# Layer 0 of a two-layer model: an order of joins and masks, and a weight of signs in two passes

## The chip, the cores and the metric

One core of a Trainium2 chip runs the whole program. The metric is the time of one execution on the device in microseconds (us). TensorE (PE in the rows) multiplies, VectorE (DVE), ScalarE (ACT) and GpSimd (POOL) do elementwise work, SyncE (SP) issues most DMA transfers. Engines run side by side and wait for one another by semaphores, which the program sets by hand.

## What is computed

Layer 0 is an attention block and a feed-forward block on the same normed input, both added to x; layer 1 (a convolution block and a mixture of experts) follows and is not touched by the change. Cut to what matters here:

```python
xn = layernorm(x)                                  # x: 32 x 256 x 128
q = rope(xn @ Wq.T)                                # 16 heads of 64
k, v = rope(xn @ Wk.T), xn @ Wv.T                  # 4 heads, each for 4 heads of q
mask = where(t >= s, exp(-slope[h] * (t - s)), 0)  # linear attention with decay
attn = ((q @ k.T) * mask) @ v                      # per head
out  = attn @ Wo.T

def binarize(w):                                   # rows of w
    return mean(abs(w), axis=1) * sign(w)
h   = gelu(xn @ binarize(w1).T + b1)               # w1: 512 x 128
ffn = h @ binarize(w2).T + b2
x   = x + out + ffn
```

The reference writes the attention in chunks of 128 with a carried state, which is the same sum. Rope multiplies by a cosine and adds the rows turned by half a head times a sine.

## The kernel before, in words

**Setup** (`setup_block`). VectorE computes the signs of w1 and w2 and the mean magnitude of each row (`alpha`), multiplies the two and adds and subtracts w as the reference does, TensorE transposes the result, and ScalarE copies it to `bw1T` and `bw2T`. SyncE meanwhile issues all loads, x among them. Each block ends when all its engines have.

**Layer 0** (`layer0_block`). A loop over 32 batches of 256 tokens, two of them written out for each turn of the loop, so that buffers alternate. Work of three batches is interleaved in each round: the current one (`cur`: scores, masks, values), the one before (`prev`: output products, second norm) and the next (`nxt`: first norm, projections, rope). Each engine has its own instructions in an order fixed by hand in its `body`, and runs them in that order. I call one pass through `body` a round.

For a batch there are five items of projected rows: k and the queries q0 to q3 (a quarter of the heads each). An item goes like this: TensorE projects it into `bank_q` (`project`, `queries`); ScalarE copies it to `head_rows` (`copy_item`, L628), once the item before the last has been joined; SyncE turns the half-heads with four DMAs into `head_turned` (`turn`, L387); VectorE multiplies the copy by the cosine (`cosine`, L741) and then, in `join`, the turned rows by the sine (L748) and adds the two (L751). TensorE's `scores` (L509) multiply q by k into the two banks `bank_s0` and `bank_s1`, one for each pair of heads; VectorE's `mask` (L737) multiplies each bank by the decay into `probs`; TensorE's `values` (L521) multiply these by v. `mask_ready` counts masks, two for each quarter.

Single products of weights and activations in fp32r are split in a high and a low part of each operand, and `product` (L486 to L488) takes three matmuls: high by high, high by low, low by high. The first layer of the feed-forward (`first_layer`) uses it on `bw1T`, with four column blocks of 128 hidden rows. ScalarE's Gelu (L668) reads its banks and adds `b1`.

Further steps that the prediction speaks of: `moments` (L724, L728) are the statistics of a norm; x with the output sums is added at L783; POOL finishes the norm with small instructions and adds at L462 (b2) and L474 (the second normed rows); L801 is the low half of turned rows for layer 1; the router's logits are multiplied by TensorE (L555) and scaled by VectorE (L764) out of bank `bank_m0`, which the second layer of the feed-forward (`second_layer`, L529) then overwrites, so it waits for `lg_ready`; the attention's output product (L534) adds to the same bank. The names `bank_m` in the rows stand for both of `bank_m0` and `bank_m1`.

Of the kernel before, what the change touches and what calls it, by code (L numbers as in the profile page):

```python
# [25 lines left out]
P = 128  # L26
# [59 lines left out]
def layer0_loads(ctx, nc, d, w):  # L86

    def sb(name, shape, dt=F32):
        return ctx.enter_context(nc.sbuf_tensor(name, shape, dt))


    w["oT"] = [sb(f"attn_outT{i}", [P, PAIRS, S]) for i in range(2)]
    flat = [o[:].rearrange("p k t -> p (k t)") for o in w["oT"]]
    wq = flat[0][:, 0:PAIRS * P].rearrange("p (k n) -> p k n", k=PAIRS)
    at = PAIRS * P
    wk = flat[0][:, at:at + KT * P].rearrange("p (k n) -> p k n", k=KT)
    at += KT * P
    wv = flat[0][:, at:at + NKV * HD]
    at += NKV * HD
    w["bw1T"] = flat[0][:, at:at + HID]  # L100
    w["wtap"] = flat[1][:, 0:TAPS * CH].rearrange("p (k h) -> p k h", k=TAPS)
    w["win"] = flat[1][:, TAPS * CH:(TAPS + 1) * CH]
    wqh, wkh, wvh = sb("wq_high", [P, PAIRS, P], F32R), sb("wk_high", [P, KT, P], F32R), sb("wv_high", [P, NKV * HD], F32R)
    wql, wkl, wvl = sb("wq_low", [P, PAIRS, P], F32R), sb("wk_low", [P, KT, P], F32R), sb("wv_low", [P, NKV * HD], F32R)
    wo = sb("woT", [P, PAIRS, D])
    rope_c, rope_s = sb("rope_cos", [P, S]), sb("rope_sin", [P, S])
    decay = sb("decay", [P, PAIRS, 2, SCW])
    b1, b2 = sb("b1_cols", [P, HB]), sb("b2_rows", [P, D])
    gate = sb("gateT", [P, E])
    rmsw = sb("rms_w", [P, 1])  # L110
    ident = sb("ident", [P, P])
    flip = sb("flip", [P, P])
    rownum = sb("row_numbers", [P, TILES])
    w["layer0"] = (wq, wqh, wql, wk, wkh, wkl, wv, wvh, wvl, wo, rope_c, rope_s, decay, b1, b2, gate, rmsw, ident, flip, rownum)
    w["x1"] = sb("x1", [P, TILES, D])
    w["s_weights"], w["s_x"] = (ctx.enter_context(nc.semaphore(n)) for n in ("s_weights", "s_x_loaded"))
    w["s_taps"] = ctx.enter_context(nc.semaphore("s_tap_loads"))
    w["tap_loads"] = [(w["win"], d["W_inT"][:, 0:CH]),
                      (flat[1][:, 0:TAPS * CH], d["conv_wT"].rearrange("k h -> (k h)").partition_broadcast(P)),
                      (w["conv_b"][:], d["conv_b"].partition_broadcast(2)), (w["pick"][:], d["pick_half"])]  # L120
    w["layer0_loads"] = [(wq, d["wq"]), (wk, d["wk"]), (wv, d["wv"]), (wo[:], d["wo"]),
             (rope_c[:], d["rope_c"]), (rope_s[:], d["rope_s"]),
             (decay[:], d["decay"]), (b1[:], d["ffn_b1"]),
             (b2[:], d["ffn_b2"].partition_broadcast(P)),
             (gate[:], d["gateT"]), (rmsw[:], d["rms_w"]),
             (ident[:], d["ident"]), (flip[:], d["flip"]), (rownum[:], d["row_numbers"])]


def setup_block(nc, d, w):

    with ExitStack() as ctx:
# [6 lines left out]
        w1 = sb("w1_rows", [P, HB, D])  # L138
        w2 = sb("w2_rows", [P, HID])
        ta, tb = sb("sign_pos", [P, HID]), sb("sign_neg", [P, HID])  # L140
        alpha = sb("alpha", [P, HB + 1])
        bw = sb("bw_rows", [P, 2, HID])
        ident = sb("ident_setup", [P, P])
        s4, aim, cre, cim = w["s4"], w["a_imag"], w["c_re"], w["c_im"]
# [48 lines left out]
        def _(act):  # L193
# [6 lines left out]
            nc.scalar.activation(s4[:, 7, :], s4[:, 5, :], ACT.Sin).then_inc(s_sin, 1)  # L200
            nc.scalar.activation(s4[:, 8, :], s4[:, 6, :], ACT.Sin).then_inc(s_sin, 1)
            act.wait_ge(s_turn, 1)
            nc.scalar.activation(w["bw1T"], pt[0][:], ACT.Copy).then_inc(s_cp, 1)
            act.wait_ge(s_turn, 2)
            nc.scalar.activation(w["bw2T"][:], pt[1][:], ACT.Copy).then_inc(s_cp, 1)

# [1 line left out]
        def _(dve):  # L208
# [11 lines left out]
            for m, src in ((0, w1[:].rearrange("p c d -> p (c d)")), (1, w2[:])):  # L220
                step(v.tensor_scalar(ta[:], src, 0.0, None, ALU.is_gt))
                step(v.tensor_scalar(tb[:], src, 0.0, None, ALU.is_lt))
                step(v.tensor_tensor(ta[:], ta[:], tb[:], ALU.subtract))
                for c in range(HB):
                    a = alpha[:, c:c + 1] if m == 0 else alpha[:, HB:HB + 1]
                    q = slice(c * P, (c + 1) * P)
                    step(v.scalar_tensor_tensor(tb[:, q], ta[:, q], a, src[:, q], ALU.mult, ALU.subtract))
                v.tensor_tensor(bw[:, m, :], tb[:], src, ALU.add).then_inc(s_bw, 1)
                dve.wait_ge(s_bw, m + 1)


# [51 lines left out]
def layer0_block(nc, d, w):  # L283
    with ExitStack() as ctx:
# [8 lines left out]

        x1, logits = w["x1"], w["logits"]
        wq, wqh, wql, wk, wkh, wkl, wv, wvh, wvl, wo, rope_c, rope_s, decay, b1, b2, gate, rmsw, ident, flip, rownum = w["layer0"]
        bw1h, bw1l = w["bw1h"], w["bw1l"]
        loads, s_w, s_x = w["layer0_loads"], w["s_weights"], w["s_x"]
        mhalf = sb("minus_half", [P, TPS])
        zero = sb("zero_rows", [P, 4, ROW])
# [179 lines left out]
        def _(pe):  # L479
# [21 lines left out]
            def scores(b, u, par):  # L501
                n = QUARTERS * b + u
                pe.wait_ge(item_ready, q_item(b, u) + 1)
                reach(pe, mask_ready, 2 * n)
                for j in range(2):
                    for c in range(TPS):
                        for h in range(2):
                            r = slice(h * HD, (h + 1) * HD)
                            last = t.matmul(bank_s[j][:, h, c * S:c * S + S - c * P], kf[par][r, u // 2, c * P:(c + 1) * P],  # L509
                                            qs[u][r, j, c * P:S], start=True, stop=True)  # L510
                    last.then_inc(s_done, 1)
# [25 lines left out]
            def first_layer(bank, half, par):  # L537
                for c in range(2):
                    rows = slice((2 * half + c) * P, (2 * half + c + 1) * P)
                    last = product(bank[:, c * S:(c + 1) * S], bw1h[:, rows], bw1l[:, rows], xnTh[par][:], xnTl[par][:])  # L540
                last.then_inc(f_done, 1)

            def body(b, par, cur, prev, nxt, old):
# [77 lines left out]
        def _(act):  # L621
# [12 lines left out]
            def body(b, par, cur, prev, nxt, old):  # L634
# [28 lines left out]
                if cur:  # L663
                    for half in range(2):
                        act.wait_ge(f_done, 2 * b + half + 1)
                        for c in range(2):
                            k = 2 * half + c
                            last = a.activation(gh[:, k, :], (m1, m0)[half][:, c * S:(c + 1) * S], ACT.Gelu, bias=b1[:, k:k + 1])  # L668
                        last.then_inc(gh_ready, 1)
                if prev:  # L670
                    act.wait_ge(rs2, b)
# [36 lines left out]
        def _(dve):  # L708
            v = nc.vector
            dve.wait_ge(s_w, 16 * len(loads))  # L710

            parts = ((wk, wkh, wkl), (wv, wvh, wvl), (wq, wqh, wql), (w["bw1T"], bw1h, bw1l))
            for whole, high, low in parts:
                v.tensor_copy(high[:], whole).then_inc(s_split, 1)
            for i, (whole, high, low) in enumerate(parts):
# [12 lines left out]
                    last = v.bn_aggr(mv[:, n, c, :], st[:, n, c, :])  # L728
                last.then_inc(ready, 1)

            def mask(b, u):
                n = QUARTERS * b + u
                for j in range(2):
                    dve.wait_ge(s_done, 2 * n + j + 1)
                    if j == 0:
                        reach(dve, av_done, n - 1)
# [16 lines left out]
            def body(b, par, cur, prev, nxt, old):  # L753
# [37 lines left out]

                    join(k_item(b + 1), slot_of(nb, 0), kf[nb], landed(b + 1, nb, 0))
                if cur:
                    mask(b, 3)
                if nxt:
                    join(q_item(b + 1, 0), slot_of(nb, 1), qs[0], landed(b + 1, nb, 1))
                    cosine(q_item(b + 1, 1), slot_of(nb, 2), qs[1])
                if prev:
                    dve.wait_ge(backh_ready, b)
# [723 lines left out]
def build_program(nc, d):  # L1523
    with ExitStack() as ctx:
# [12 lines left out]
             "conv_b": sb("conv_b_row", [2, CH]), "pick": sb("pick_half", [2, 2])}  # L1537
        w["x2T_all"] = w["h_rows"][:].rearrange("p t e -> p (t e)")[:, 0:B * S].rearrange("p (b t) -> p b t", b=B)
        with ExitStack() as first:
            w["bw1h"] = first.enter_context(nc.sbuf_tensor("bw1T_high", [P, HID], F32R))  # L1540
            w["bw1l"] = first.enter_context(nc.sbuf_tensor("bw1T_low", [P, HID], F32R))
            w["bw2T"] = first.enter_context(nc.sbuf_tensor("bw2T", [P, HID], F32))
            layer0_loads(first, nc, d, w)
            setup_block(nc, d, w)
# [71 lines left out]
```

## Time and profile before

| | us |
|---|---|
| median of three runs | 1624.4 |
| lowest and highest | 1622.38, 1625.57 |
| the profiled execution's own time | 1623.25 |
| its span, first to last instruction | 1621.3 |
| busy PE, DVE, ACT, POOL | 1464.4, 1008.3, 635.3, 469.7 |

Layer 0's loop takes the first 22 of 40 slices of the span, up to about 864 us. TensorE's granted clock is 0.982 of full speed over the span. A row of a timeline gives the start of a group, how long it took, the engine, the line in the code, the operation, what is written <- what is read, how many there are, and in brackets the idle time of the engine before it with what ended it. A group with x2 is two instructions one after the other. The record of one instruction can overlap that of the next on the same engine by a little.

### The profile page before, as it was taken

How to read it: one execution, taken by the hardware profiler on the slowest of the kernel's cores; microseconds unless marked ns; L12 is line 12 of the kernel's file. 1: busy time of each engine (PE TensorE's matmuls, PEld its weight loads, DVE VectorE, ACT ScalarE, POOL GpSimd, SP SyncE). 2: the span in 40 equal slices, each digit the busy share in tenths (PEclk: the TensorE clock that was granted, in tenths of full speed). 3: DMA queues.
4: the chain of work that ended last, by engine and by line, in shares of the span. 5: the costliest groups of instructions: out<-in, count | busy, mean ns of one | idle time of the engine just before them, and what ended most of it. 6: DMA issues, size and time to landing. Idle time of an engine off the chain costs nothing. (4 is left out here: it accounts for less than half of the span.)

```text
span 1621.3 us, 39869 instructions
## 1 busy us (share of the span) xinstructions
PE 1464.4 (90%) x12452; PEld 1282.6 (79%) x12453; DVE 1008.3 (62%) x2288; ACT 635.3 (39%) x1413; POOL 469.7 (29%) x708
## 2 busy tenths in 40 slices
PE   0699999999999999999996999766699999999898
PEld 0588888888888888888885788644599999999787
DVE  5488787887878878788783489322244444444355
ACT  1244344443444434444342223211244444444365
POOL 2112121222212222122121067672133333333332
PEclk9999999999999999999998899899799999999999
DMA  8123332323323233232332433999611111111176
GB/s 258 41 71 78 89 91 73 88 75 88 92 73 88 75 88 91 74 88 75 88 91 80 142 113 118 314 361 303 182 49 47 48 47 46 49 46 49 36 240 177
DMA packets 180979, 175.13 MB, mean 108 GB/s; under 512 B 25687, under 2 KB 155482, under 8 KB 180698
## 3 DMA queue, kind: packets, MB, share of 16 engines
q1 hardware_dynamic: 156474, 142.80, 31.0%
q0 software_dynamic: 8448, 17.58, 3.0%
q10 hardware_dynamic: 16016, 14.23, 2.8%
q8 instruction: 23, 0.38, 0.1%
q14 instruction: 18, 0.15, 0.0%
HBM read 84.45 MB, written 48.12 MB: 82 GB/s over the span
## 5 line engine op out<-in xcount | busy, mean ns | idle before, releaser
L737 DVE TENSOR_TENSOR probs<-bank_s,decay 128x768 f32<-128x768 f32 x256 | 233.0, 951 | 7.2 <-PE bank_s L509 6.5
L509 PE MATMUL bank_s<-q_roped,k_roped 64*128 64x256 f32 (+1 forms) x2048 | 204.8, 340 | 14.5 <-DVE q_roped L751 14.5
L1359 POOL DMA_INDIRECT scratch_shares<-slot_result,slot_home x136 | 130.2, 957 | 297.4 <-DVE slot_home L1335 292.5
L509 PEld LDWEIGHTS bank_s<-q_roped,k_roped 64*128 64x128 f32 x2048 | 168.8, 189 | 46.3 <-issue 21.5
L521 PE MATMUL bank_av<-probs,v_rows 128*64 128x256 f32 (+1 forms) x2048 | 195.8, 334 | 0.2 <-ACT attn_outT L632 0.2
L632 ACT ACTIVATE attn_outT<-bank_av 128x512 f32<-128x512 f32 x128 | 76.7, 599 | 253.4 <-PE bank_av L521 253.4
L521 PEld LDWEIGHTS bank_av<-probs,v_rows 128*64 128x64 f32 x2048 | 127.6, 137 | 53.2 <-issue 1.4
L1338 DVE TENSOR_TENSOR slot_rowsT_low<-bank_rowsT,slot_rowsT_high 128x128 fp32r<-128x128 f32 x136 | 39.7, 292 | 208.8 <-ACT slot_rowsT_high L1314 208.8
L1310 ACT ACTIVATE silu_a<-bank_a 128x448 f32<-128x448 f32 x136 | 74.0, 544 | 220.9 <-PE bank_g L1267 220.9
L628 ACT ACTIVATE head_rows<-bank_q 128x512 f32<-128x512 f32 x160 | 95.7, 598 | 161.3 <-PE bank_q L488 139.1
L446 POOL TENSOR_SCALAR ln_var_eps<-ln_mean_var 128x2 f32<-128x2 f32 x64 | 14.3, 223 | 483.2 <-issue 269.2
L943 POOL DMA_INDIRECT scratch_slot_in<-h_rows,slot_of_choice x128 | 127.9, 999 | 85.7 <-DVE slot_of_choice L1091 47.0
L1289 PE MATMUL bank_result<-w2T,hiddenT 112*128 x1088 | 145.8, 277 | 5.8 <-issue 5.7
L1289 PEld LDWEIGHTS bank_result<-w2T,hiddenT 112*128 112x128 f32 x1088 | 132.1, 192 | 11.2 <-issue 11.1
L534 PE MATMUL bank_m<-woT,attn_outT 128*128 128x128 f32 x1024 | 124.8, 275 | 0.0
L534 PEld LDWEIGHTS bank_m<-woT,attn_outT 128*128 128x128 f32 x1024 | 119.5, 192 | 0.0
L748 DVE TENSOR_TENSOR head_turned<-head_turned,rope_sin 128x512 f32<-128x512 f32 x160 | 109.5, 684 | 5.1 <-DMA head_turned<-head_rows 4.7
L751 DVE TENSOR_TENSOR q_roped<-q_roped,head_turned 128x512 f32<-128x512 f32 x128 | 98.8, 772 | 13.3
L741 DVE TENSOR_TENSOR q_roped<-head_rows,rope_cos 128x512 f32<-128x512 f32 x128 | 88.4, 691 | 20.9 <-ACT head_rows L628 17.0
L974 PE MATMUL bank_x<-taps_then_toeplitz,conv_in_high 128*128 128x256 f32 x256 | 79.6, 311 | 13.7 <-DMA conv_in_low<-scratch_x2T_low 13.7
L486 PE MATMUL bank_q<-xnT_high,wq_high 128*128 128x256 f32 x256 | 85.5, 334 | 1.4 <-ACT head_rows L628 1.4
L1342 DVE TENSOR_TENSOR hidden<-bank_g,silu_a 128x448 f32<-128x448 f32 x136 | 83.5, 614 | 1.5 <-ACT silu_a L1310 1.5
(267 smaller groups left out, 3277.1 us busy)
## 6 DMA issues: line engine op xcount, KB each, us to landing
head_turned<-head_rows SPq DMA_DIRECT2D x640, 64.0 KB, 2.0
toeplitz<-scratch_kpad SPq DMA_DIRECT2D x24, 1024.0 KB, 10.8
scratch_slot_in<-zero_rows SPq DMA_DIRECT2D x34, 264.0 KB, 2.8
slot_rows<-scratch_slot_in SPq DMA_DIRECT2D x136, 66.0 KB, 1.8
taps_then_toeplitz<-scratch_kpad SPq DMA_DIRECT2D x8, 1024.0 KB, 11.2
expert_shares<-scratch_shares SPq DMA_DIRECT2D x32, 256.0 KB, 4.1
x<-in_x SPq DMA_DIRECT2D x8, 512.0 KB, 7.3
scratch_x2T<-x2T SPq DMA_DIRECT2D x32, 128.0 KB, 1.8
```

The lines of the kernel that those rows point to most:

```text
L486: t.matmul(out, high, other_high, start=True, stop=False)
L509: last = t.matmul(bank_s[j][:, h, c * S:c * S + S - c * P], kf[par][r, u // 2, c * P:(c + 1) * P], qs[u][r, j, c * P:S], start=True, stop= ...
L521: last = t.matmul(bank_av[h * HD:(h + 1) * HD, j * S + c * P:(j + 1) * S], vb[:, c, g * HD:(g + 1) * HD], pp[u % 2][:, j, h, c * S:c * S + ...
L534: last = t.matmul(m0[:, q], oT[at][:, k, q], wo[:, k, :], start=False, stop=(k == PAIRS - 1))
L628: a.activation(raw[at][:].rearrange("p j t -> p (j t)"), bank_q[:], ACT.Copy).then_inc(item_copied, 1)
L737: v.tensor_tensor(pp[u % 2][:, j], bank_s[j][:, :, 0:SCW], decay[:, 2 * u + j], ALU.mult).then_inc(mask_ready, 1)
L741: v.tensor_tensor(dst[:], raw[at][:], rope_c[:].unsqueeze(1).to_broadcast([P, 2, S]), ALU.mult).then_inc(cos_done, 1)
L748: v.tensor_tensor(rot[at][:], rot[at][:], rope_s[:].unsqueeze(1).to_broadcast([P, 2, S]), ALU.mult).then_inc(sin_done, 1)
L751: v.tensor_tensor(dst[:], dst[:], rot[at][:], ALU.add).then_inc(item_ready, 1)
L943: g.indirect_dma_start(d["slot_in"], bass.IndirectOffsetOnAxis(ap=slot[:, k, t:t + 1], axis=0), hrows[:, t, :], None).then_inc(sent, 16)
L1289: last = t.matmul(bank_o[par][:, 0:P], aT[par][:, k, :], w2[:, bass.ds(e, 1), k, :].rearrange("p a n -> p (a n)"), start=(k == 0), stop=(k ...
L1359: g.indirect_dma_start(d["shares"], bass.IndirectOffsetOnAxis(ap=home[at][:, 0:1], axis=0), orow[ring][:], None).then_inc(stored[ring], 16)
```

## The change

It has three parts. (1) The scores of a quarter wait for each of the two banks apart: ahead of pair j for mask j of the quarter before, where both masks were awaited ahead of the first pair. (2) VectorE joins q0 of the next batch between the two masks of the current batch's quarter 3, where it came behind both; the cosine of q1 follows the second mask. (3) The first layer of the feed-forward multiplies by the plain signs of w1 (`sign1T`), which fp32r holds exactly, so that two matmuls stand for three; the row means `alpha` come in as the scale of the Gelu. `alpha` lives on from setup, and splitting `bw1T` in layer 0's opening falls away.

```diff
@@ setup_block
@@ vector
                 step(v.tensor_scalar(tb[:], src, 0.0, None, ALU.is_lt))
-                step(v.tensor_tensor(ta[:], ta[:], tb[:], ALU.subtract))
-                for c in range(HB):
-                    a = alpha[:, c:c + 1] if m == 0 else alpha[:, HB:HB + 1]
-                    q = slice(c * P, (c + 1) * P)
-                    step(v.scalar_tensor_tensor(tb[:, q], ta[:, q], a, src[:, q], ALU.mult, ALU.subtract))
-                v.tensor_tensor(bw[:, m, :], tb[:], src, ALU.add).then_inc(s_bw, 1)
+                if m == 0:
+                    v.tensor_tensor(bw[:, m, :], ta[:], tb[:], ALU.subtract).then_inc(s_bw, 1)
+                else:
+                    step(v.tensor_tensor(ta[:], ta[:], tb[:], ALU.subtract))
+                    step(v.scalar_tensor_tensor(tb[:], ta[:], alpha[:, HB:HB + 1], src, ALU.mult, ALU.subtract))
+                    v.tensor_tensor(bw[:, m, :], tb[:], src, ALU.add).then_inc(s_bw, 1)
@@ layer0_block, tensor
             def scores(b, u, par):
                 n = QUARTERS * b + u
                 pe.wait_ge(item_ready, q_item(b, u) + 1)
-                reach(pe, mask_ready, 2 * n)
                 for j in range(2):
+                    reach(pe, mask_ready, 2 * n - 1 + j)
                     for c in range(TPS):
@@
                     rows = slice((2 * half + c) * P, (2 * half + c + 1) * P)
-                    last = product(bank[:, c * S:(c + 1) * S], bw1h[:, rows], bw1l[:, rows], xnTh[par][:], xnTl[par][:])
+                    out = bank[:, c * S:(c + 1) * S]
+                    t.matmul(out, sign1T[:, rows], xnTh[par][:], start=True, stop=False)
+                    last = t.matmul(out, sign1T[:, rows], xnTl[par][:], start=False, stop=True)
@@ scalar
-                            last = a.activation(gh[:, k, :], (m1, m0)[half][:, c * S:(c + 1) * S], ACT.Gelu, bias=b1[:, k:k + 1])
+                            last = a.activation(gh[:, k, :], (m1, m0)[half][:, c * S:(c + 1) * S], ACT.Gelu, bias=b1[:, k:k + 1],
+                                                scale=alpha[:, k:k + 1])
@@ vector
-            parts = ((wk, wkh, wkl), (wv, wvh, wvl), (wq, wqh, wql), (w["bw1T"], bw1h, bw1l))
+            parts = ((wk, wkh, wkl), (wv, wvh, wvl), (wq, wqh, wql))
@@
-            def mask(b, u):
+            def mask(b, u, pairs=(0, 1)):
                 n = QUARTERS * b + u
-                for j in range(2):
+                for j in pairs:
@@
                 if cur:
-                    mask(b, 3)
+                    mask(b, 3, pairs=(0,))
                 if nxt:
                     join(q_item(b + 1, 0), slot_of(nb, 1), qs[0], landed(b + 1, nb, 1))
+                if cur:
+                    mask(b, 3, pairs=(1,))
+                if nxt:
                     cosine(q_item(b + 1, 1), slot_of(nb, 2), qs[1])
```

VectorE in one round, from the join of k of the next batch to the logits, before (L737 is a mask, L748 and L751 a join, L741 a cosine):

```order
L751 TENSOR_TENSOR k_roped<-k_roped,head_turned 128x512
L737 TENSOR_TENSOR probs<-bank_s,decay 128x768 x2
L748 TENSOR_TENSOR head_turned<-head_turned,rope_sin 128x512
L751 TENSOR_TENSOR q_roped<-q_roped,head_turned 128x512
L741 TENSOR_TENSOR q_roped<-head_rows,rope_cos 128x512
L801 TENSOR_TENSOR x2T_back_low<-bank_m,x2T_back_high 128x256
L724 BN_STATS ln_stats<-x 128x6 x2
L728 BN_AGGR ln_mean_var<-ln_stats 128x2 x2
L737 TENSOR_TENSOR probs<-bank_s,decay 128x768 x2
L764 TENSOR_SCALAR logits<-bank_m,ln_rstd 128x8 x2
```

and with the change, where line numbers are one more and L805 stands for L801:

```order
L752 TENSOR_TENSOR k_roped<-k_roped,head_turned 128x512
L738 TENSOR_TENSOR probs<-bank_s,decay 128x768
L749 TENSOR_TENSOR head_turned<-head_turned,rope_sin 128x512
L752 TENSOR_TENSOR q_roped<-q_roped,head_turned 128x512
L738 TENSOR_TENSOR probs<-bank_s,decay 128x768
L742 TENSOR_TENSOR q_roped<-head_rows,rope_cos 128x512
L805 TENSOR_TENSOR x2T_back_low<-bank_m,x2T_back_high 128x256
L725 BN_STATS ln_stats<-x 128x6 x2
L729 BN_AGGR ln_mean_var<-ln_stats 128x2 x2
L738 TENSOR_TENSOR probs<-bank_s,decay 128x768 x2
L765 TENSOR_SCALAR logits<-bank_m,ln_rstd 128x8 x2
```

One mask of the two has moved behind the join of q0, and ahead of the cosine of q1 and all that follows.

TensorE in the same round, the first layer of the feed-forward, before (two of its four blocks):

```order
L486 MATMUL bank_m<-xnT_high,bw1T_high 128x256
L487 MATMUL bank_m<-xnT_low,bw1T_high 128x256
L488 MATMUL bank_m<-xnT_high,bw1T_low 128x256
L486 MATMUL bank_m<-xnT_high,bw1T_high 128x256
L487 MATMUL bank_m<-xnT_low,bw1T_high 128x256
L488 MATMUL bank_m<-xnT_high,bw1T_low 128x256
```

and with the change (three of four blocks):

```order
L539 MATMUL bank_m<-xnT_high,sign1T 128x256
L540 MATMUL bank_m<-xnT_low,sign1T 128x256
L539 MATMUL bank_m<-xnT_high,sign1T 128x256
L540 MATMUL bank_m<-xnT_low,sign1T 128x256
L539 MATMUL bank_m<-xnT_high,sign1T 128x256
L540 MATMUL bank_m<-xnT_low,sign1T 128x256
```

Each block has one matmul less, 8 where there were 12, in the same place, ahead of the scores of quarter 3.

## Rows read from the trace of the kernel before

**Rows 1.** who waited for whom, 120 to 840 us: waiting < released by: total us, times, longest

```profile
DVE xnT_low L773 <- ACT xnT_high L651: 48.6, 28, 1.7
...
ACT head_rows L628 <- DVE q_roped L751: 17.6, 29, 0.6
...
PE bank_s L509 <- DVE q_roped L751: 10.7, 28, 0.9
```

**Rows 2.** timeline of TensorE over one round: start, duration, engine, line, operation

```profile
403.23 1.58 PE L509 MATMUL bank_s<-q_roped,k_roped 64*128 64x256 f32 x16
...
407.00 0.28 PE L486 MATMUL bank_m<-xnT_high,bw1T_high 128*128 128x256 f32 x1
...
408.51 1.58 PE L509 MATMUL bank_s<-q_roped,k_roped 64*128 64x256 f32 x16
...
413.93 1.58 PE L509 MATMUL bank_s<-q_roped,k_roped 64*128 64x256 f32 x16 [0.35 <-DVE q_roped L751]
...
418.25 1.13 PE L529 MATMUL bank_m<-bw2T,gelu_h 128*128 128x128 f32 x8
...
428.56 1.58 PE L509 MATMUL bank_s<-q_roped,k_roped 64*128 64x256 f32 x16
```

**Rows 3.** timeline of VectorE over the same round

```profile
402.76 0.42 DVE L783 TENSOR_TENSOR x<-bank_m,x 128x256 f32 x1 [1.40 <-PE bank_m L534]
...
404.21 1.82 DVE L737 TENSOR_TENSOR probs<-bank_s,decay 128x768 f32<-128x768 f32 x2
405.95 0.68 DVE L748 TENSOR_TENSOR head_turned<-head_turned,rope_sin 128x512 f32<-128x512 f32 x1
406.73 0.69 DVE L751 TENSOR_TENSOR q_roped<-q_roped,head_turned 128x512 f32<-128x512 f32 x1
...
410.15 1.82 DVE L737 TENSOR_TENSOR probs<-bank_s,decay 128x768 f32<-128x768 f32 x2
411.97 0.69 DVE L748 TENSOR_TENSOR head_turned<-head_turned,rope_sin 128x512 f32<-128x512 f32 x1
412.76 1.04 DVE L751 TENSOR_TENSOR q_roped<-q_roped,head_turned 128x512 f32<-128x512 f32 x1
...
415.48 1.82 DVE L737 TENSOR_TENSOR probs<-bank_s,decay 128x768 f32<-128x768 f32 x2
417.73 0.37 DVE L764 TENSOR_SCALAR logits<-bank_m,ln_rstd 128x8 f32 x2 [0.43 <-PE bank_m L555]
```

**Rows 4.** timelines of ScalarE and of POOL over the same round

```profile
407.52 0.60 ACT L628 ACTIVATE head_rows<-bank_q 128x512 f32<-128x512 f32 x1 [0.61 <-DVE q_roped L751]
...
412.13 1.12 POOL L474 TENSOR_TENSOR x<-x,xn 128x256 f32 x1
...
417.21 0.73 POOL L462 TENSOR_TENSOR x<-x,b_rows 128x256 f32 x1
```

**Rows 5.** the last of q0's four transfers: SyncE's timeline, and its line alone

```profile
409.96 0.60 SPq L387 DMA_DIRECT2D head_turned<-head_rows  x1
...
DMA to landing us min/median/max: 2.0/2.0/2.0
```

**Rows 6.** groups by line and shape: count, busy us, mean ns, idle before

```profile
L698 ACT ACTIVATE h_rows<-xn,ln_rstd 128x128 f32 x56 | 19.5, 406 | 0.0
...
L684 ACT ACTIVATE squares<-xn 128x128 f32<-128x128 f32 x64 | 19.3, 302 | 1.0
```

**Rows 7.** timeline of the opening

```profile
21.45 8.80 SPq L174 DMA_DIRECT2D x<-in_x  x6
...
36.10 1.21 DVE L717 TENSOR_TENSOR bw1T_low<-attn_outT,bw1T_high 128x512 fp32r<-128x512 f32 x1
36.82 1.38 POOL L436 CAST taps_then_toeplitz<-attn_outT 128x1024 fp32r<-128x1024 f32 x1
37.23 1.00 DVE L718 TENSOR_SCALAR gateT<-gateT,rms_w 128x8 f32<-128x8 f32 x1
...
46.55 0.88 ACT L646 ACTIVATE xn<-x,ln_shift,ln_rstd 128x128 f32<-128x128 f32 x2 [23.43 <-POOL ln_shift L451]
```

More of the change, by code:

```diff
@@ L98, in layer0_loads @@
     wv = flat[0][:, at:at + NKV * HD]
-    at += NKV * HD
-    w["bw1T"] = flat[0][:, at:at + HID]
     w["wtap"] = flat[1][:, 0:TAPS * CH].rearrange("p (k h) -> p k h", k=TAPS)
@@ L140, in setup_block @@
         ta, tb = sb("sign_pos", [P, HID]), sb("sign_neg", [P, HID])
-        alpha = sb("alpha", [P, HB + 1])
+        alpha = w["alpha"]
         bw = sb("bw_rows", [P, 2, HID])
@@ L202, in _ @@
             act.wait_ge(s_turn, 1)
-            nc.scalar.activation(w["bw1T"], pt[0][:], ACT.Copy).then_inc(s_cp, 1)
+            nc.scalar.activation(w["sign1T"][:], pt[0][:], ACT.Copy).then_inc(s_cp, 1)
             act.wait_ge(s_turn, 2)
@@ L295, in layer0_block @@
         wq, wqh, wql, wk, wkh, wkl, wv, wvh, wvl, wo, rope_c, rope_s, decay, b1, b2, gate, rmsw, ident, flip, rownum = w["layer0"]
-        bw1h, bw1l = w["bw1h"], w["bw1l"]
+        sign1T, alpha = w["sign1T"], w["alpha"]
         loads, s_w, s_x = w["layer0_loads"], w["s_weights"], w["s_x"]
@@ L1539, in build_program @@
         with ExitStack() as first:
-            w["bw1h"] = first.enter_context(nc.sbuf_tensor("bw1T_high", [P, HID], F32R))
-            w["bw1l"] = first.enter_context(nc.sbuf_tensor("bw1T_low", [P, HID], F32R))
+            w["sign1T"] = first.enter_context(nc.sbuf_tensor("sign1T", [P, HID], F32R))
+            w["alpha"] = first.enter_context(nc.sbuf_tensor("alpha", [P, HB + 1], F32))
             w["bw2T"] = first.enter_context(nc.sbuf_tensor("bw2T", [P, HID], F32))
```

## The prediction, made before the changed kernel ran

> **What bounds the kernel now.** The change lies in layer 0, so I read first who waits for whom inside it (the list of waits, 120 to 840 us, 28 rounds of the batch loop) [rows 1]: the rotated queries hold up TensorE once in every round and ScalarE's copies once in every round. Then one round on each engine. TensorE's scores of quarter 2 start at 403.23 and again at 428.56 us [rows 2]: a round takes 25.33 us. In it TensorE stands still in one place that shows, 0.35 us ahead of the scores at 413.93, which open the next batch; everything else is back to back. So TensorE seems to be the bound, and a saved matmul seems to be worth its time. VectorE's rows [rows 3] tell another story. From 402.76, where it gets the output sums of TensorE, to 417.3 it has no gap worth naming.
>
> The round is a ring through four engines. (1) VectorE adds x at 402.76, takes moments, masks, and joins q3 until 406.73 + 0.69 = 407.42. (2) ScalarE's copy of q0 of the next batch waits for that join and runs 407.52 to 408.12 [rows 4]. (3) SyncE sends q0 turned by halves in four transfers, the last at 409.96, which lands 2.0 us later, at 411.96 [rows 5]. (4) VectorE joins q0 from 411.97 to 412.76 + 1.04 = 413.80. (5) TensorE starts the scores at 413.93 and works up to the output sums that set off the next (1).
>
> The point to see is in (4). Two instructions of VectorE that wait for nothing overlap a little in the record: masks 404.21 + 1.82 = 406.03, the next from 405.95. Ahead of q0's join there is no such overlap: masks 410.15 + 1.82 = 411.97, join from 411.97, which is also the landing. **The join of q0 starts when its transfer has landed; the two masks in front of it cover that wait up to the last 0.08 us.** No idle time is on show, and still the masks are not what holds it up.
>
> **The change part by part.**
>
> *Signs in two passes.* Of 12 matmuls per batch 4 go. Twelve start between 407.00 and the scores at 408.51 [rows 2], 0.12 us or a little less each, so 4 are about 0.47 us, 15 us over 32 batches. But they lie between (1) and (5), beside VectorE's part of the ring: TensorE only comes to the scores 0.47 us sooner, and its wait grows from some 0.4 to 0.9. Alone it is worth nothing in the loop. In the last batch the scores of quarter 3 stand behind a join as well, so I give it nothing there either.
>
> *Join of q0 ahead of the second mask.* The second mask, 0.87 us from start to start, would have given 0.87 us if the join could start at 411.1. It can't: the landing stays at 411.96, because (1) to (3) are untouched. The join keeps its place in time, VectorE idles 0.85 us in front of it, and the second mask now runs behind it. The blocked time of the addition, 1.04 us beside POOL's 1.12 us addition at 412.13 [rows 4], stays as well, as POOL still asks during the join's first half.
>
> *Scores that wait per pair.* The first pair starts at 413.93 as now. The second mask runs from 413.80 less the usual 0.08, 413.72, to 414.67, the second pair could start with it at 413.93 + 0.79 = 414.72 (half of 1.58), and with the 0.13 us from q0's end to TensorE's start the mask lets it go at 414.80. So TensorE loses 0.1 us, which is hidden by what follows.
>
> *What is queued behind the moved mask.* Cosine, the low half of the turned rows, moments and the two masks of the next batch's quarter 0, all 0.87 us later. Those masks start at 415.48 now and at 416.35 then, and end at 418.17. Behind them come the logits, which now wait 0.43 us for TensorE and start at 417.73. Then they start at 418.17 - 0.08 = 418.09 and end at 418.46 instead of 418.10. TensorE's second layer needs them: it starts at 418.25 [rows 2], 0.15 us behind their end, and then at 418.61. **That is 0.36 us later, on TensorE's part of the ring, with nothing behind it that could take it back** before the output sums. Later on VectorE waits 1.7 us in each round for ScalarE's half of the next batch's normed rows [rows 1], so its own delay does not build up.
>
> The delayed join and logits meet in 29 pairs of rounds and, with less of it (0.3), in the last: 29 * 0.36 + 0.3 = 10.7 us more. Bounds: 0, if the logits had 0.4 us to spare that I don't see, and 0.87 a round (27 us), if the whole of the mask came through. I take 0.36, as both ends of it are rows.
>
> *Scale in the Gelu.* Four instructions a batch get a column as scale. The nearest rows are a copy with such a scale, 406 ns, and a square without one, 302 ns, both 128x128 [rows 6]: 0 to 0.15 us each, I take 0.1. ScalarE's xn2, the squares and POOL's chain behind them move by 0.4 us, so POOL's addition asks at 412.5 instead of 412.13, still before the join's first half ends at 412.66. Nothing on the ring.
>
> *Opening.* The setup shrinks by some VectorE work, hidden: SyncE issues loads until 21.45 + 8.80 = 30.25 us [rows 7], and the next block begins behind that. In layer 0's opening VectorE no longer splits a weight (1.21 us for the low part and a cast shorter than that). The first normed rows wait for POOL, at 46.55, so only what POOL gains when VectorE leaves it alone counts: 0 to 1.7 us less, I take 0.4, near the lower end, since POOL has work of its own up to there.
>
> **Sum**, against the profiled execution's own 1623.25 us: +10.7 - 0.4 = 1633.6, say **1634 us**. The median of the three runs, 1624.4, is 1.15 above that execution and the runs spread over 3.2, so I leave the number where it is. About 0.2% (3.2 us) is what a measurement of this kernel tells from no change.
>
> **Rivals.**
>
> *A, the addition slips out of POOL's way.* If the Gelu's scale costs 0.15 us or more each, POOL's addition asks only when the join's second half (412.76) has been started. That then takes 0.69 instead of 1.04, everything behind it is 0.35 us earlier, and 0.36 - 0.35 leaves nothing: 1623.25 + 0.3 - 0.4, about 1623. For it: the margin is only 0.15 to 0.25 us. Against: the rows give 0.1 each. Chance 14%.
> The rule behind this is in the Trainium skill, "SBUF — State Buffer", Who interferes with whom: a VectorE instruction with two SBUF inputs and a GpSimd one that reads SBUF exclude each other, and the first to issue holds the ports. The trace agrees (1.04 beside 1.12).
>
> *B, the change does what its order suggests.* The join starts 0.87 us sooner, the second mask ends when the join ends today, and TensorE gains its first pair of scores, 0.79 us, which the two-pass signs pay for on its side. 31 rounds * 0.75 to 0.79 is about 23.5 us: 1600. It needs a landing 0.85 us earlier than the one read. Against: the landing and the missing overlap. For: only that a landing is read to 0.1 us. Chance 9%.
>
> *C, the logits get blocked.* POOL's addition of b2 is set off by the moments and moves with them, from 417.21 to 418.08, for 0.73 us: right onto the logits. In the opening a scaling of 128x8 took 1.00 us while POOL cast 128x1024 [rows 7]. If POOL held the logits, they would end at 418.81 + 0.37 = 419.18 and the round would lose 1.08 us: 1623 + 32, 1655. Against: the logits read PSUM, the slow scaling read SBUF. Chance 5%.
> By the same section of the Trainium skill an instruction of VectorE with at most one SBUF input outside its two-port modes is not held by GpSimd; by that rule C would be nothing. No row here shows the logits beside such an addition.
>
> **Numbers.** Forecast (1629 to 1640) 72%, A 14%, B 9%, C 5%. The range must take in A and the forecast with its bounds: 1622 to 1641. Faster by over 0.2%: B and 1 of A, 0.10. Within 0.2%: 13 of A and 1 of the forecast, 0.14. Slower by over 0.2%: 71 of the forecast and C, 0.76.
>
> **What would show it.** The round 25.7 us long. VectorE idle 0.8 us ahead of q0's join, ended by the transfer of the turned rows. TensorE waiting 0.8 us or so ahead of the next batch's scores, so no less than before. The second layer of the feed-forward released by the logits, with 0.3 to 0.4 us of idle time in each round, where there is hardly any now. The join's addition still at 1.04. I am wrong if the join starts well before four transfers could land, if that addition falls to 0.69 (A), or if the logits take more than 0.3 us each (C).

## The result and the profile after

The changed kernel takes 1632.22 us in the median of five runs (1631.13 to 1633.7), the kernel before 1624.4. The ratio is 1.0055 with a 95% interval of 1.004 to 1.007: 0.55% slower, more than the 0.2% that can be told from nothing. It is estimated from all runs of both kernels; the quotient of the two medians alone is 1.0048. The profiled execution of the changed kernel took 1631.13 us, its span is 1628.0 against 1621.3.

The list of waits over the loop, 120 to 840 us, of the changed kernel (who waited <- for whom: total us, times, longest):

```profile
DVE xnT_low L774 <- ACT xnT_high L651: 39.4, 28, 1.4
...
DVE head_turned L749 <- DMA head_turned<-head_rows: 26.0, 28, 1.7
PE bank_s L507 <- DVE q_roped L752: 25.0, 28, 1.6
...
PEld bank_m L527 <- issue: 8.6, 28, 0.3
```

In the kernel before the wait for the turned rows was this:

```profile
DVE head_turned L748 <- DMA head_turned<-head_rows: 1.4, 2, 1.0
```

Now VectorE waits 28 times, 26.0 us in all, for them to land: the wait that the two masks had covered. The second layer (L527) shows idle time ahead of its weights in each round, 8.6 us over 28, a line that the kernel before does not have. TensorE's wait ahead of the scores has grown from 10.7 to 25.0 us, since it comes to them earlier with 4 matmuls gone from the stretch in front. VectorE's wait for ScalarE's half of the normed rows has shrunk from 48.6 to 39.4 us: there VectorE takes its own delay back.

VectorE's timeline over the same round as in [rows 3], which here lies about 0.6 us later:

```profile
410.75 0.95 DVE L738 TENSOR_TENSOR probs<-bank_s,decay 128x768 f32<-128x768 f32 x1
412.55 0.69 DVE L749 TENSOR_TENSOR head_turned<-head_turned,rope_sin 128x512 f32<-128x512 f32 x1 [0.86 <-DMA head_turned<-head_rows]
413.35 1.04 DVE L752 TENSOR_TENSOR q_roped<-q_roped,head_turned 128x512 f32<-128x512 f32 x1
414.32 0.94 DVE L738 TENSOR_TENSOR probs<-bank_s,decay 128x768 f32<-128x768 f32 x1
...
416.94 1.82 DVE L738 TENSOR_TENSOR probs<-bank_s,decay 128x768 f32<-128x768 f32 x2
418.68 0.35 DVE L765 TENSOR_SCALAR logits<-bank_m,ln_rstd 128x8 f32 x2
418.94 1.02 DVE L749 TENSOR_TENSOR head_turned<-head_turned,rope_sin 128x512 f32<-128x512 f32 x1
```

Read it beside the one of before. One mask at 410.75, then 0.86 us of nothing, ended by the transfer; the join at 412.55; its addition still 1.04 us long; the second mask at 414.32; the two masks of the next batch 1.46 us later against the clock of before (416.94, where 0.58 of it is the round's own later start); the logits at 418.68, at once behind the masks, where they had waited 0.43 us for TensorE.

TensorE's timeline over that round, to be read with [rows 2]:

```profile
403.82 1.58 PE L507 MATMUL bank_s<-q_roped,k_roped 64*128 64x256 f32 x16
...
407.59 0.28 PE L539 MATMUL bank_m<-xnT_high,sign1T 128*128 128x256 f32 x1
...
408.63 1.58 PE L507 MATMUL bank_s<-q_roped,k_roped 64*128 64x256 f32 x16
...
414.53 1.71 PE L507 MATMUL bank_s<-q_roped,k_roped 64*128 64x256 f32 x16 [0.82 <-DVE q_roped L752]
...
419.17 1.13 PE L527 MATMUL bank_m<-bw2T,gelu_h 128*128 128x128 f32 x8
...
429.48 0.70 PE L507 MATMUL bank_s<-q_roped,k_roped 64*128 64x256 f32 x4
```

The eight matmuls of the signs take from 407.59 to 408.63, 1.04 us with the step to the scores, where twelve took 1.51 (407.00 to 408.51). The scores of the next batch wait 0.82 us (0.35 before), and their block is 1.71 us long (1.58 before), since the second pair waits for the moved mask. From the join's start to the second layer it is 419.17 - 412.55 = 6.62 us, and was 418.25 - 411.97 = 6.28: the 0.34 us that each round lost. The round is 429.48 - 403.82 = 25.66 us, and was 25.33.

ScalarE and POOL in that round, to be read with [rows 4]:

```profile
408.11 0.60 ACT L628 ACTIVATE head_rows<-bank_q 128x512 f32<-128x512 f32 x1 [0.61 <-DVE q_roped L752]
408.60 1.93 ACT L668 ACTIVATE gelu_h<-bank_m,b_cols,alpha 128x256 f32<-128x256 f32 x4
```

```profile
413.09 0.75 POOL L472 TENSOR_TENSOR x<-x,xn 128x256 f32 x1
...
418.68 0.73 POOL L460 TENSOR_TENSOR x<-x,b_rows 128x256 f32 x1
```

The Gelu's four instructions now span 1.93 us; before they spanned 1.56 from 408.01. That is 0.09 us for each scale. POOL's addition asks at 413.09, during the first half of the join (412.55 to 413.24), and so still goes ahead of the second half. The other addition of POOL, that of b2, starts at 418.68, the very start of the logits.

### The profile page after: what moved, and what is told of

It is laid out like the page before. It is cut to its first block and busy times, and to the rows that moved or that the text cites. A ratio compares the mean times of both kernels' runs of the same rounds, so it can differ in the third digit from the quotient of the medians.

```text
span 1628.0 us, 39603 instructions
## 1 busy us (share of the span) xinstructions
PE 1454.8 (89%) x12324; PEld 1269.0 (78%) x12325; DVE 1011.6 (62%) x2278; ACT 643.7 (40%) x1413; POOL 457.9 (28%) x708
## 5 line engine op out<-in xcount | busy, mean ns | idle before, releaser
L749 DVE TENSOR_TENSOR head_turned<-head_turned,rope_sin 128x512 f32<-128x512 f32 x160 | 120.3, 752 | 33.0 <-DMA head_turned<-head_rows 33.0
```

What stands on the lines that cost most here:

```text
L749: v.tensor_tensor(rot[at][:], rot[at][:], rope_s[:].unsqueeze(1).to_broadcast([P, 2, S]), ALU.mult).then_inc(sin_done, 1)
```

## The experiments

All times are medians; each kernel was compared with the kernel before on the same chip, and the ratio is to that. The kernel before had a median of 1624.4 us beside the changed kernel, 1623.8 beside four others (signs in the old order, new order alone, logits in m1, one transfer by ScalarE with the new order) and 1623.69 beside the last four. The round is the mean of 24, between the starts of the scores of quarter 2 in batches 6 and 30, from the trace of one execution.

| kernel | us | ratio, 95% interval | scores in batch 6, 30 | round |
|---|---|---|---|---|
| before | 1624.4 | | 225.78, 834.16 | 25.35 |
| changed | 1632.22 | 1.0055 (1.004 to 1.007) | 224.18, 840.15 | 25.67 |
| signs, old order | 1623.88 | 1.0008 (0.9997 to 1.002) | 223.40, 831.80 | 25.35 |
| new order alone | 1632.59 | 1.0064 (1.005 to 1.0077) | 224.95, 841.07 | 25.67 |
| changed, logits in m1 | 1621.4 | 0.9986 (0.9975 to 0.9998) | 222.38, 829.39 | 25.29 |
| changed, POOL behind the join | 1622.57 | 0.9992 (0.9982 to 1.0002) | 224.49, 832.17 | 25.32 |
| changed, one transfer by ScalarE | 1604.15 | 0.988 (0.9864 to 0.9895) | 223.01, 815.52 | 24.69 |
| the same, old order | 1608.04 | 0.9909 (0.9894 to 0.9923) | 217.29, 815.11 | 24.91 |
| logits in m1, one by ScalarE | 1590.32 | 0.9801 (0.9788 to 0.9814) | 217.24, 800.99 | 24.32 |
| logits in m1, two by ScalarE | 1609.12 | 0.9909 (0.9894 to 0.9925) | 219.50, 818.85 | 24.97 |

### Which of the three parts made it slower

The signs without the new order:

```diff
                 if cur:
-                    mask(b, 3, pairs=(0,))
+                    mask(b, 3)
                 if nxt:
                     join(q_item(b + 1, 0), slot_of(nb, 1), qs[0], landed(b + 1, nb, 1))
-                if cur:
-                    mask(b, 3, pairs=(1,))
-                if nxt:
                     cosine(q_item(b + 1, 1), slot_of(nb, 2), qs[1])
```

> The changed kernel with both masks of quarter 3 ahead of q0's join again: the signs in two passes, the Gelu's scale and the waits per pair stay. My theory: in the loop the signs lie beside VectorE's part of the ring and are worth nothing, so the round is 25.33 us as before, TensorE's wait ahead of the next batch's scores grows from 0.35 to about 0.8 us, and the time is that of before less the 1.3 us of the opening, about 1623. Rival 1, the signs pay for themselves and only the order cost time: a round of 24.86, 1608. Rival 2, the Gelu's scale is what made it slower: a round of 25.65, 1632.

The new order without the signs (to the kernel before):

```diff
-                reach(pe, mask_ready, 2 * n)
                 for j in range(2):
+                    reach(pe, mask_ready, 2 * n - 1 + j)
...
                 if cur:
-                    mask(b, 3)
+                    mask(b, 3, pairs=(0,))
                 if nxt:
                     join(q_item(b + 1, 0), slot_of(nb, 1), qs[0], landed(b + 1, nb, 1))
+                if cur:
+                    mask(b, 3, pairs=(1,))
+                if nxt:
                     cosine(q_item(b + 1, 1), slot_of(nb, 2), qs[1])
```

> The kernel before with nothing but the new order (second mask of quarter 3 behind q0's join) and the waits per pair; three passes on the split weight stay. My theory: the order alone makes the round 25.66 us and the time 1633 to 1635, with the logits ahead of the second layer as the new wait and TensorE's wait ahead of the scores at about 0.35. Rival, the signs or the Gelu's scale have a part in the loss: a round nearer 25.33, 1624 to 1629.

The waits in the loop, 120 to 820 us, of the kernel with the signs and the old order:

```profile
PE bank_s L507 <- DVE q_roped L752: 24.9, 28, 1.6
```

and of the new order alone:

```profile
DVE head_turned L748 <- DMA head_turned<-head_rows: 23.9, 27, 1.4
...
PE bank_s L509 <- DVE q_roped L751: 10.3, 27, 0.8
PEld bank_m L529 <- issue: 8.2, 27, 0.3
```

The signs in the old order leave the round at 25.35 us to the hundredth: the whole 0.47 us of matmuls saved went into the wait ahead of the scores (24.9 us against 10.7, or 0.51 more a round). The new order alone has the 25.67 of the full change, with the wait for the transfer and the one ahead of the second layer, and with TensorE's wait ahead of the scores at 10.3 (10.7 before). Both kernels have the waits per pair. The loss is the order's, all of it. The time of the signs kernel is not below that of before, as the ratio says; my 1.3 us for its opening was less than the runs can tell.

### How the moved mask gets into the round

Logits in the free half of bank m1, which the second layer does not write:

```diff
                     pe.wait_ge(backl_ready, b - 1)
+                    if cur:
+                        pe.wait_ge(v_ready, b + 1)
+                    reach(pe, lg_ready, b - 2)
                     for c in range(TPS):
-                        last = t.matmul(m0[:, c * E:(c + 1) * E], x2T[par][:, c * P:(c + 1) * P], gate[:], start=True, stop=True)
+                        last = t.matmul(m1[:, S + c * E:S + (c + 1) * E], x2T[par][:, c * P:(c + 1) * P], gate[:], start=True, stop=True)
...
                     pe.wait_ge(gh_ready, 2 * b)
-                    reach(pe, lg_ready, b - 1)
                     second_layer(0)
...
                     reach(pe, v_ready, b + 1)
+                    if old:
+                        pe.wait_ge(lg_ready, b - 1)
                     for c in range(TPS):
                         last = t.transpose(m1[:, c * P:(c + 1) * P], xn[:, c, :], ident[:])
...
                 if cur:
+                    if old and not nxt:
+                        pe.wait_ge(lg_ready, b - 1)
                     first_layer(m1, 0, par)
...
-                                               m0[:, c * E:(c + 1) * E], rstd[:, 2, c:c + 1], None, ALU.mult)
+                                               m1[:, S + c * E:S + (c + 1) * E], rstd[:, 2, c:c + 1], None, ALU.mult)
```

> The changed kernel with the router's logits multiplied into the free half of bank m1 in place of m0, so that the second layer no longer waits for VectorE to read them; TensorE waits for that ahead of the transposes of the next normed rows, about 2 us later. My theory: the logits are the only way by which the moved mask costs time, so the 0.33 us go: a round of 25.33 to 25.36 and 1621 to 1624. Rival, the delay reaches the round by another way (the second pair of scores, the norm's moments behind the mask): the round stays at 25.6 or more, 1630 to 1633.

The round falls to 25.29 us, 0.04 to 0.07 under what I had written, and under the 25.35 of before. The 0.13 us by which the second pair of scores is held up is still in it. TensorE's rows from the logits' matmuls to the output product show what pays for that. The kernel before, the changed kernel, and this one:

```profile
416.89 0.61 PE L555 MATMUL bank_m<-gateT,x2T 128*128 128x8 f32 x4
...
419.21 1.95 PE L534 MATMUL bank_m<-woT,attn_outT 128*128 128x128 f32 x16
```

```profile
417.62 0.61 PE L555 MATMUL bank_m<-gateT,x2T 128*128 128x8 f32 x4
...
420.14 1.95 PE L532 MATMUL bank_m<-woT,attn_outT 128*128 128x128 f32 x16
```

```profile
413.25 0.61 PE L558 MATMUL bank_m<-gateT,x2T 128*128 128x8 f32 x4
...
415.39 1.95 PE L532 MATMUL bank_m<-woT,attn_outT 128*128 128x128 f32 x16
```

That stretch takes 2.32 us before, 2.52 in the changed kernel and 2.14 here, for the same work. So the wait for the logits cost TensorE 0.18 us a round even in the kernel before, which its list of waits does not show. The changed kernel adds 0.20 to that and 0.13 at the second pair, together the 0.33 that a round lost. This kernel keeps the 0.13 and saves the 0.18: 25.35 + 0.13 - 0.18 = 25.30, with 25.29 measured. The delayed join (26.8 us of waiting for the transfer) and the wait ahead of the scores are both still there:

```profile
DVE head_turned L755 <- DMA head_turned<-head_rows: 26.8, 29, 1.9
PE bank_s L507 <- DVE q_roped L758: 25.0, 28, 1.6
```

So the logits ahead of the second layer set what the moved mask costs: VectorE has no gap from the join to the logits, and the second layer starts 0.14 us behind their end (0.15 before). The second pair's 0.13 lies inside that delay. The old order with the logits in m1 was not run; by the same rows it would gain some 0.18 us a round, an estimate.

### What holds up the join of q0

One of the four transfers of q0 leaves from ScalarE's queue:

```diff
-            def turn(item, at):
+            def turn(item, at, count=4):
                 sp.wait_ge(item_copied, item + 1)
-                for to, start in ((0, 32), (32, 0), (64, 96), (96, 64)):
+                for to, start in quarters[:count]:
                     sp.dma_start(rot[at][to:to + 32], raw[at][start:start + 32]).then_inc(turned[at], 16)
...
-                    turn(q_item(b + 1, 0), slot_of(nb, 1))
+                    turn(q_item(b + 1, 0), slot_of(nb, 1), count=3)
...
-                    copy_item(q_item(b + 1, 0), slot_of(nb, 1))
+                    at = slot_of(nb, 1)
+                    copy_item(q_item(b + 1, 0), at)
+                    act.wait_ge(item_copied, q_item(b + 1, 0) + 1)
+                    for to, start in quarters[3:]:
+                        act.dma_start(rot[at][to:to + 32], raw[at][start:start + 32]).then_inc(turned[at], 16)
```

> The changed kernel with one of q0's four transfers issued by ScalarE right behind its copy, three by SyncE, so that the last is issued some 0.63 us sooner. My theory, by which the landing holds up q0's join: the join starts 0.6 us sooner after the copy (3.8 in place of 4.4 us) and the round loses 0.6 us, 25.05; if ScalarE's later chain also lets POOL's addition slip behind the join, whose second half then takes 0.69 in place of 1.04 us, it loses 0.35 more, 24.7. Time 1602 to 1614. Rival, the landing was not what held up the join: the round stays at 25.65 or grows by what ScalarE loses, 1632 or more.

VectorE and ScalarE in one round of it:

```profile
402.76 0.95 DVE L744 TENSOR_TENSOR probs<-bank_s,decay 128x768 f32<-128x768 f32 x1
403.94 0.69 DVE L755 TENSOR_TENSOR head_turned<-head_turned,rope_sin 128x512 f32<-128x512 f32 x1 [0.24 <-DMA head_turned<-head_rows]
404.74 0.69 DVE L758 TENSOR_TENSOR q_roped<-q_roped,head_turned 128x512 f32<-128x512 f32 x1
405.35 0.95 DVE L744 TENSOR_TENSOR probs<-bank_s,decay 128x768 f32<-128x768 f32 x1
```

```profile
400.12 0.60 ACT L630 ACTIVATE head_rows<-bank_q 128x512 f32<-128x512 f32 x1 [0.60 <-DVE q_roped L758]
400.75 0.52 ACTq L668 DMA_DIRECT2D head_turned<-head_rows  x1
```

From the copy's start at 400.12 to the join's at 403.94 it is 3.82 us; in the changed kernel it was 412.55 - 408.11 = 4.44. The round falls by 0.98 us to 24.69, 1604.15 us: 0.62 for the landing, and 0.35 for the addition, 0.69 us long now, since ScalarE's later chain brings POOL's own addition (at 406.21) behind it. The idle time ahead of the join, 0.24 us, is still the transfer's.

The same transfer with the old order (the diffs of the first and of this experiment together):

> The changed kernel with both masks of quarter 3 ahead of q0's join again, and one of q0's four transfers issued by ScalarE. My theory: in this order the masks end only 0.08 us ahead of the landing, so an earlier landing gives 0.08, and ScalarE's later chain lets POOL's addition slip behind the join, which gives 0.35: a round of 24.92 us, 1609 to 1613. Against 24.69 with the new order this is what the order is worth once the transfer is early. Rival, the landing alone held the ring: a round as with the new order, 24.7, 1604; or the slip doesn't come: 25.27, 1621.

24.91 us, where I had 24.92; the time, 1608.04, is a little under the 1609 to 1613 that I had. So the landing alone was not the whole hold: with the old order the masks stand there as a second one, 0.08 us behind the first, and of the 0.44 us that this kernel gained on the one before, 0.35 are the addition's. Only with an early landing is the new order worth something: 24.91 - 24.69 = 0.22 us a round.

### POOL's part, alone

```diff
-                    wait_apart(pool, (s_c, 1), (xn2_ready, b))
+                    wait_apart(pool, (s_c, 1), (xn2_ready, b), *([(item_ready, q_item(b + 1, 0) + 1)] if nxt else []))
                     g.tensor_tensor(rows, rows, xn2[:], ALU.add).then_inc(xres_ready, 1)
```

> The changed kernel with one more wait: POOL's addition of the second normed rows comes only when q0 of the next batch has been joined. It tries rival A of the prediction by itself. My theory: the join's second half takes 0.69 in place of 1.04 us, the ring loses 0.35, a round of 25.31 us and 1619 to 1624. Rival, something else than POOL stretches that addition: it stays at 1.04 and the round at 25.66, 1632.

Groups by line and shape of this kernel, 120 to 800 us (count | busy us, mean ns | idle before):

```profile
L752 DVE TENSOR_TENSOR q_roped<-q_roped,head_turned 128x512 f32<-128x512 f32 x107 | 74.1, 692 | 11.2
...
L472 POOL TENSOR_TENSOR x<-x,xn 128x256 f32 x26 | 19.0, 730 | 30.0 <-DVE q_roped L752 30.0
```

Over all four quarters the addition means 692 ns, the same as undisturbed; none of them is at 1.04 any more. The round is 25.32. One more wait, on an engine that nobody was waiting for there, made up for the loss of the change. It did not undo it: the weights of the second layer still wait 8.3 us in the loop. The same wait in the kernel before was not run.

### Both, and how far it goes

> The changed kernel with both the logits in the free half of m1 and one of q0's four transfers issued by ScalarE. Alone these gave rounds of 25.29 and 24.69 us. My theory: with the join early, what is left of the wait for the logits (about 0.25 us ahead of the second layer) goes too, and TensorE without waits is the bound: 25.35 - 0.41 - 0.10 - 0.47 = 24.37, so a round of 24.4 to 24.5 and 1594 to 1599. Rival, VectorE's chain or ScalarE's later work holds it: a round of 24.6 or more, 1601 or more.

> As the kernel with both edits, but two transfers issued by ScalarE and two by SyncE. My theory: TensorE is the bound at 24.37 us already, so a landing 0.6 us sooner gives nothing more, and ScalarE's issue of a second transfer (0.5 us) makes the second normed rows 0.5 us later, which may hold up their transposes on TensorE: a round of 24.4 to 24.8, 1594 to 1608. Rival, the landing still holds the ring: under 24.3.

The waits in the loop of the first:

```profile
DVE head_turned L761 <- DMA head_turned<-head_rows: 8.4, 29, 1.0
...
PE bank_s L509 <- DVE q_roped L764: 1.1, 2, 0.6
```

and of the second:

```profile
PEld bank_m L614 <- issue: 18.6, 27, 0.7
...
PE bank_m L614 <- ACT xn L690: 13.6, 28, 0.5
```

With one transfer by ScalarE and the logits in m1 the round is 24.32 us and the time 1590.32, below the 1594 to 1599 that I had expected. The round is a little under the 24.37 that I had summed up for TensorE without waits. That sum took 0.10 us for the logits' hold; with the 0.18 read above it is 24.29. TensorE waits for the scores in only 2 rounds of 28. That is 2.0% under the kernel before, and the fastest of all. By its trace TensorE is the bound there. What the two passes and the order are each worth in that kernel was not run.

Two transfers by ScalarE are too many. ScalarE's rows in one round of this kernel, and then of the one with a single transfer:

```profile
399.19 1.42 ACTq L674 DMA_DIRECT2D head_turned<-head_rows  x2
...
402.54 0.88 ACT L690 ACTIVATE xn<-x,ln_shift,ln_rstd 128x128 f32 x2
```

```profile
416.74 0.52 ACTq L674 DMA_DIRECT2D head_turned<-head_rows  x1
...
419.12 0.88 ACT L690 ACTIVATE xn<-x,ln_shift,ln_rstd 128x128 f32 x2
```

One issue takes ScalarE 0.52 us and two take 1.42, so the second costs 0.9 and not the 0.5 that I had written. The second normed rows (L690) start 3.35 us behind the first issue, where it was 2.38. They come late for their transposes on TensorE (L614), which wait 28 times, 13.6 us in all. The queue of weight loads runs ahead of the matmuls and shows the same hold as 18.6 us. The round is 24.97, and I had allowed at most 24.8. TensorE's wait is 0.49 of the 0.65 us by which this round is longer; where the rest goes stays open.

## Why the prediction was right

Forecast 1634 us, measured 1632.2, slower by 0.55% with the chances on that side. The forecast of the change itself was 10.3 us; the medians differ by 7.8. The rounds say a little more: between batches 6 and 30 the changed kernel lost 7.6 us in 24 rounds, which is 9.2 in 29; with 0.2 in the last round and 0.46 gained in the opening that is 8.9 us, and 0.55% of 1624.4 us is 8.9 us as well.

- *The ring and the landing.* Right, and shown: the join kept its place with 0.86 us of idle time ahead of it, ended by the transfer (0.85 forecast), and moved by 0.62 us when the last transfer was issued that much sooner. The missing overlap of 0.08 us between two instructions was a true reading.
- *Signs worth nothing in the loop.* Right, and shown: 25.35 with them and without. The wait ahead of the scores is 0.82 us (forecast "to 0.9").
- *The moved mask through the logits.* Right in place and near in size: 0.34 a round by the rows, 0.32 in the mean, 0.36 forecast. The logits alone set it, as the rows show and the experiment with m1 bears out. Two readings were short of this. TensorE was not back to back behind the logits, since that wait already cost it 0.18 us a round. And the sum for all rounds came out by luck: over the 29 rounds between batches 1 and 30 the changed kernel lost (840.15 - 94.09) - (834.16 - 98.58) = 10.5 us, with 10.4 forecast, but 2.9 of that fell in the five rounds before batch 6, where 0.32 a round is 1.6. There the join of q0 waited up to 1.69 us for its transfer, and the signs with the old order lost 1.2 us in the same five rounds, where the order can have no part. Why the transfers land later there stays open.
- *The waits per pair.* The second pair held up by 0.13 us (forecast 0.1), hidden behind the logits in this kernel.
- *The Gelu's scale.* 0.09 us each, forecast 0.1; POOL's addition stayed ahead, and the join's second half at 1.04 us. Rival A did not come, but it is a true mechanism: made on purpose it gives 25.32. The Trainium skill, "SBUF — State Buffer", Who interferes with whom, has an instruction of VectorE with two SBUF inputs and one of GpSimd that reads SBUF contend, and the order of issue decide who blocks. The rows agree: 1.04 with POOL ahead, 0.69 with POOL behind.
- *Rival B* needed an earlier landing. With it the order gives 0.22 us a round, in place of 0.75 to 0.79. The logits hold the second layer there too: its weights wait 9.2 us in the loop. With the logits in m1 as well the round falls by another 0.37 us; how much of that is the signs' was not run.
- *Rival C.* The logits took 0.35 us with POOL's addition starting at the same 418.68, as against 0.37 before. The rows of the kernel before could have told as much, against what the prediction says of them: POOL's addition ran from 417.21 to 417.94 and the logits started inside it, at 417.73. What that addition does hold is the next instruction, the first half of q1's join: 1.02 us in place of 0.68. That reads two tiles of SBUF where the logits read PSUM and one scale from SBUF. By the same section of the Trainium skill an instruction like the first contends with GpSimd's reads, and one with a single SBUF input, outside the two-port modes, does not. The rows agree. I had not listed this; it was covered, as VectorE still waited 1.4 us later in the round.
- *The opening.* POOL's gain was 0.46 us (0.4 forecast): from VectorE's first cast to the first normed rows 15.40 us for 15.86, and 15.39 to 15.41 in the seven other kernels with the signs, 15.87 in the one without. The rows came 1.31 us earlier in the profiled execution (45.24 for 46.55). The other 0.85 is the block's earlier start (29.84 for 30.69), behind loads that SyncE issued in 7.90 us in place of 8.80, and the sum had nothing for it. In the other kernels with the signs the rows came between 45.03 and 46.27, and at 46.99 with the old signs, so I don't count the 0.85 as the change's.
- *What the sum did not have.* In the first round the changed kernel gained another 3.4 us in this one execution, see below. That, with the opening, is why the profiled spans differ by 6.7 us and not by 10.

## What to carry to other kernels

An engine with no gap is not thereby the bound: if one of its instructions starts exactly where a transfer lands, and without the small overlap that its neighbours have, the work in front of it is only cover, and work moved out of the cover comes back as a delay behind it. Ahead of moving an instruction follow the loop once around through the engines, and ask of each wait what is second; here the landing and the masks were 0.08 us apart, so an earlier landing or earlier masks could give at most that much alone. And cheap instructions that free a bank (two of 8 columns here) belong in a bank that the critical product doesn't need.

## What was not expected of the hardware

By the spacing of its matmuls TensorE comes up to full speed at another moment in each run. Its timeline in the kernel before:

```profile
62.77 0.41 PE L487 MATMUL bank_q<-xnT_low,wq_high 128*128 128x256 f32 x1
62.98 0.41 PE L488 MATMUL bank_q<-xnT_high,wq_low 128*128 128x256 f32 x1
...
68.96 2.69 PE L521 MATMUL bank_av<-probs,v_rows 128*64 128x256 f32 x16
...
71.80 0.28 PE L487 MATMUL bank_q<-xnT_low,wq_high 128*128 128x256 f32 x1
71.92 0.28 PE L488 MATMUL bank_q<-xnT_high,wq_low 128*128 128x256 f32 x1
```

and in the changed kernel:

```profile
58.23 2.93 PE L507 MATMUL bank_s<-q_roped,k_roped 64*128 64x256 f32 x16 [2.78 <-DVE q_roped L752]
...
61.31 0.28 PE L485 MATMUL bank_q<-xnT_low,wq_high 128*128 128x256 f32 x1
61.43 0.28 PE L486 MATMUL bank_q<-xnT_high,wq_low 128*128 128x256 f32 x1
```

A matmul of 256 columns follows the last after 0.21 us, and from some moment on after 0.12, about what 256 columns take at 1.2 and at 2.4 GHz. The granted clock does not show the step; for the stretch from 58 to 72 us of the kernel before it says 1.00, the level of 2.4 GHz (busy times by engine, then the clock, the share of DMA and GB/s):

```profile
58.00:72.00 14.00, 11.02 (x59) 8.30 (x60) 10.04 (x17) 2.17 (x6) 1.36 (x4) 1.00 0.16 39
```

The step came between 68.96 and 71.80 us before, and between 58.23 and 61.31 us in the changed kernel; in the eight further kernels the first fast pair lies between 59.97 and 69.37. What sets the moment no run here tells. In both kernels TensorE had stood 2.8 us ahead of a block of scores (at 59.53 and at 58.23) and then worked on. The kernel before stayed slow beyond that block and stood once more, for 1.45 us, before the step. Where the step comes early the first round is shorter: up to the scores of quarter 2 of batch 0 the changed kernel took 3.4 us less from its first normed rows on. That is as much as the spread of the runs of one kernel, and a reason to read a change of this size from the length of its rounds and not from one span.
